# Where VectorE scales the expert weight units within a step of the group part

### What is the reference?

```python
h = _L0_tok_ref(x, kernel, bias)              # convolution of 9 taps, window norm scale, tanh, bias, relu
h = h + attn(_layernorm(h))                   # k, v, q; decayed outer-product state; output layer
h = h + ffn(_layernorm(h))                    # 8 experts, top 2
...
def kan_linear(x, base_w, spline_w, scaler, grid):
    base = jax.nn.silu(x) @ base_w.T
    sb = b_splines(x, grid)
    spline = jnp.einsum('nic,oic->no', sb, spline_w * scaler[..., None])
    return base + spline
```

### Which lines change?

In VectorE's program for a step of the group part, the calls `weight(0)` to `weight(4)` stood between pieces of the groups' work. Now all five stand together at the end of the step, behind `dve_h2`. The same 48 units are scaled with the same instructions in the same order; the programs of the other engines are the same text, SyncE's stores and loads still follow each unit as it is scaled.

```diff
--- before.py
+++ after.py
@@ -1138,13 +1138,10 @@
                     dve_wsq(dve, g1, par)
                 if g3 is not None:
                     dve_x2(dve, g3, par)
-                weight(0)
                 if g1 is not None:
                     dve_wscale(dve, g1, par)
-                weight(1)
                 if g2_ is not None:
                     dve_v(dve, g2_, 1 - par)
-                weight(2)
                 if g3 is not None:
                     dve_logits(dve, g3, par)
                     dve_max(dve, g3, par)
@@ -1155,7 +1152,6 @@
                     dve_hot(dve, g3, par)
                     dve_chosen(dve, g3, par)
                     dve_gates(dve, g3, par)
-                weight(3)
                 if g3 is not None:
                     dve_place(dve, g3, par)
                 if g1 is not None:
@@ -1166,7 +1162,8 @@
                     dve_xn(dve, g1, par)
                 if g2_ is not None:
                     dve_h2(dve, g2_, 1 - par)
-                weight(4)
+                for i in range(WPS):
+                    weight(i)
 
             steps(step, dve)
```

### What does the profiler show before the change?

The page is one execution under the profiler, slowest core; times in us unless marked ns, Lnnn a source line. Parts: engine busy times, 40 slices in busy tenths (PEclk is TensorE's granted clock), DMA queues, the critical chain, the costliest instruction groups (busy, mean ns, idle before and its releaser), DMA issues.

```text
span 1075.3 us, 27350 instructions
## 1 busy us (share of the span) xinstructions
PE 983.5 (91%) x8138; PEld 953.9 (89%) x8138; DVE 877.5 (82%) x1873; ACT 609.2 (57%) x1417; POOL 304.8 (28%) x259
## 2 busy tenths in 40 slices
PE   5897888616999999999999999999999999999994
PEld 4776777516999999999999999999999999999994
DVE  3686676754999989999899988999889998899964
ACT  1121121106777667776677766777677766777642
POOL 3347777560011221112221221111211212212122
PEclk9787787557999999999999999999999999999998
DMA  8777778656100010000010566300010000000000
GB/s 323 273 272 274 261 269 302 238 165 211 52 14 10 10 12 10 12 10 10 10 14 10 185 204 213 100 10 10 10 12 12 10 10 11 11 12 10 7 9 8
DMA packets 57076, 96.96 MB, mean 90 GB/s; under 512 B 9240, under 2 KB 38136, under 8 KB 57048
## 3 DMA queue, kind: packets, MB, share of 16 engines
q1 hardware_dynamic: 42296, 88.20, 24.1%
q0 software_dynamic: 14752, 8.44, 5.8%
HBM read 269.43 MB, written 35.97 MB: 284 GB/s over the span
## 4 chain that ended last, share of the span: by engine, by line
PE 78%; POOL 10%; issue 6%; DVE 4%; DMA 1%; ACT 1%; SPq 0%; POOLq 0%; DVEq 0%
PE bank L895 49%; PE bank L907 24%; POOL routed L549 6%; PE bank L339 1%; DVE xn L604 1%; PE bank L327 1%; POOL y L511 1%; PE bank L325 1%; POOL hb L527 1%; PE bank L884 1%; POOL rstd L534 1%; POOL rstd L518 1%; DVE feat_mid L1297 0%; DMA xs<-x 0%; POOL wnorm L505 0%
## 5 line engine op out<-in xcount | busy, mean ns | idle before, releaser
L895 PE MATMUL bank<-feat_in,wb 128*128 128x128 f32 x4752 | 544.1, 276 | 2.4 <-DVE feat_in L1257 2.4
L895 PEld LDWEIGHTS bank<-feat_in,wb 128*128 128x128 f32 x4752 | 538.6, 193 | 2.7 <-DVE feat_in L1257 2.7
L907 PE MATMUL bank<-wb,feat_mid 128*128 128x128 f32 x2376 | 277.9, 276 | 7.2 <-DVE feat_mid L1303 7.2
L907 PEld LDWEIGHTS bank<-wb,feat_mid 128*128 128x128 f32 x2376 | 272.0, 193 | 7.8 <-DVE feat_mid L1303 7.8
L1093 POOL DMA_INDIRECT out<-ye,tag x66 | 122.9, 1863 | 490.4 <-ACT ye L1021 459.0
L994 ACT ACTIVATE g<-bank 128x256 f32<-128x256 f32 x66 | 25.3, 384 | 233.5 <-PE bank L895 233.5
L1297 DVE SCALAR_TENSOR_TENSOR feat_mid<-u_mid,p_mid 128x256 f32<-128x256 f32 x264 | 94.5, 421 | 2.3
L1101 POOL DMA_DIRECT2D tag<-routed x66 | 37.3, 565 | 180.6 <-DMA out<-ye,tag 168.2
L962 ACT ACTIVATE dist_mid<-u_mid 128x256 f32<-128x256 f32 x264 | 87.4, 404 | 1.4 <-DVE u_mid L1265 1.4
L1283 DVE TENSOR_TENSOR a_mid<-a_mid,m_mid 128x1024 f32<-128x1024 f32 x66 | 80.7, 1223 | 1.0 <-ACT a_mid L1012 1.0
L1291 DVE SCALAR_TENSOR_TENSOR p_mid<-a_mid,z_mid 128x1024 f32<-128x1024 f32 x66 | 80.7, 1222 | 0.1
(11 more groups left out here) (127 smaller groups left out, 1077.7 us busy)
## 6 DMA issues: line engine op xcount, KB each, us to landing
wb<-w_scaled SPq DMA_DIRECT2D x396, 512.0 KB
wst<-wraw SPq DMA_DIRECT2D x48, 576.0 KB, 7.1
wb<-wbase SPq DMA_DIRECT2D x396, 64.0 KB
w_scaled<-wst SPq DMA_DIRECT2D x48, 512.0 KB, 5.6
xr<-routed SPq DMA_DIRECT2D x66, 64.0 KB, 1.8
xs<-x SPq DMA_DIRECT2D x8, 250.0 KB, 5.0
out<-h SPq DMA_DIRECT2D x8, 234.0 KB
tag<-routed POOLq DMA_DIRECT2D x66, 1.0 KB, 2.0
```

The source lines that it names most:

```text
L895: mm = pe.matmul(hid_ps[p][k // 2][:, k % 2, :], wb[k][:, c, :], feat_in[p][:, c, :], start=(c == 0), stop=(c == KC - 1))
L907: mm = pe.matmul(y_ps[p], feat_mid[p][:, c, f, :], wb[4 + f][:, c, :], start=(f == 0 and c == 0), stop=(f == 1 and c == KC - 1))
```

### How long did it take before?

| what | value |
|---|---|
| median of 3 runs | 1080.11 us (1076.9 to 1085.25) |
| the profiled execution: its time, its span | 1076.98 us, 1075.3 us |
| PE, DVE, ACT, POOL busy over the whole span | 91%, 82%, 57%, 28% |
| line 315, the 48 scalings (DVE) | 58.6 us busy, mean 1230 ns |
| line 549, the 64 scatter issues (POOL) | 75.4 us busy, mean 1178 ns, 18.8 us idle ahead of them |
| 92 to 115 us: PE, DVE, ACT, POOL busy | 17.60, 15.84, 5.03, 16.89 of 23.00 us |
| the same stretch: granted clock, DMA share | 0.76, 0.72 |
| 276 to 299 us (experts): PE, DVE, ACT, POOL busy | 21.36, 22.20, 17.71, 2.50 of 23.00 us |

### Faster or slower?

The edit cost 2.0% of the run time.

| | before | after |
|---|---|---|
| median | 1079.07 us (1076.9 to 1085.25, 4 runs) | 1102.29 us (1098.28 to 1103.59, 4 runs) |
| ratio | | 1.0199, 95% interval 1.0149 to 1.025 |
| the profiled execution, its span | 1076.98 us, 1075.3 us | 1098.28 us, 1096.6 us |
| DVE, POOL busy, share of the span | DVE 82%, POOL 28% | DVE 80%, POOL 27% |
| the 64 scatter issues | 75.4 us, mean 1178 ns | 68.2 us, mean 1065 ns |

The account below looks back on a forecast made before the run. A ring through VectorE and GpSimd bounds a group-part step. Losses of 7 us in three steps, 4 to 5 us in the four ahead and some 4 us in the last, together 15 us, gave most likely 1095 us, range 1086 to 1102.

Parts of the forecast that it names:

- the term for the first four steps: Group part, the four steps ahead, where fewer scatters give anything back: 4 to 5 us lost, from the same 5.8 us.
- the transfers: DMA gets bursts of five stores and loads, but a step leaves it time to drain them; no loss was counted.
- The step of the ring: VectorE and GpSimd, wsq to next wsq: 1.5 to first issue, issues 10.2, to end of ve 9.2, units 5.8; 26.7 us.
- The three steps that the sum took from rows: Group part, 100.36 to 173.43 us: 0.8 us more for the first step, 3.1 us for each of the next two; 7 us.
- The last steps: End of the group part: units stand ahead of the last x2, so of the last group's places and scatters; some 4 us lost.
- The relief of GpSimd: Eight scatter issues without units beside them should take 10.2 us instead of 12.7; 2.5 us a step won back.
- The strongest way to the other side: GpSimd wins back over 2.5 us a step, next wsq's waits absorb more burst; about 1080 us; within 1% had chance 0.24.

### Why was the prediction right in its direction and too small in its size?

The kernel went from 1079.07 us to 1102.29 us. The forecast was 1095 us, with 1102 as the top of its range; the measured time is 0.3 us above it. The path was the right one; the term for the first four steps was too small, and the transfers were left out of it.

**The main cause** is that VectorE's time for the five units came to stand where nothing hides it. The step of the group part that has scatters is a ring through two engines: VectorE's `wsq` (of the window norm), GpSimd's `wnorm`, eight scatter issues and bias of `y`, VectorE's `h`, `xn`, `h2` and `ve`, and the next `wsq`. Between `ve` and the next `wsq` TensorE's window sums take about 2.6 us, which hid the one unit that stood there. Five take 5.8 us in one piece, and `wsq` starts when they end. With a quarter of each unit scaled, the difference between "at the end" and "spread" fell from 23.2 us to 8.1 us, so some 15 us are VectorE's time for the units. And it isn't a price for each unit moved: with two at the end (2.35 us, inside the window sums) the kernel took 1077.8 us, with three (3.49 us) 1081.4 us, with all five 1102.3 us, where the kernel before took 1078.5 to 1079.5 us.

**The step of the ring was sized rightly.** Forecast was 26.7 us: 1.5 to the first issue, 10.2 for the issues, 9.2 to the end of `ve`, 5.8 for the units. Measured was 26.31 us: 1.49, 10.02, 9.18 (122.29 to 131.47) and 5.62. The 10.2 is a slip: eight issues of 0.97 us and the seven gaps of 0.30 us between them make 9.9 us. The three steps that the sum took from rows were to lose 7 us and lost 6.0 (73.07 us before, 79.03 after). The last steps were to lose 4 us and lost 3.4 by the end of the last scatter issue, 5.2 by the time the first rows reached TensorE.

**The relief of GpSimd was real and small.** In the step of before from 100.36 us, the four scatter issues that ran beside a unit took 2.07, 1.25, 1.62 and 1.76 us, the other four 0.97 or 0.98. After the change the eight take 10.0 us in place of 12.7. Each of the four ended 0.84 to 0.91 us after the unit beside it, somewhat less than an undisturbed issue's length. And two steps later an issue that had started first was not held up:

```profile
101.76 1.22 DVE L315 SCALAR_TENSOR_TENSOR wst<-wst 128x1024 f32<-128x1024 f32 x1
101.82 2.07 POOL L549 DMA_INDIRECT routed<-rows,pos  x1
...
152.29 1.05 POOL L549 DMA_INDIRECT routed<-rows,pos  x1 [0.23 <-issue]
152.48 1.22 DVE L315 SCALAR_TENSOR_TENSOR wst<-wst 128x1024 f32<-128x1024 f32 x1
```

This looks like blocking, not sharing. The Trainium skill, "SBUF — State Buffer", section "SBUF: two separate sides", has VectorE and GpSimd take a shared port pair as an exclusive lock for a whole instruction, whichever starts first, where the VectorE operation has two inputs in SBUF (as a unit has) and the GpSimd operation reads SBUF. By that rule, the trace agrees, with 2.07 us for the issue that came second and 1.05 us for the one that came first. The strongest way to the other side, that this relief would balance the burst, is what happens with two units at the end (ratio 0.9977) and nearly so with three (1.0018, 0.9992 to 1.0044); with five it gives back 2.7 us in the step from 100.36 us, and the burst puts 3.1 us more between `ve` and `wsq` (5.62 in place of 2.50).

**The term that was mis-sized** is that of the first four steps: 4 to 5 us forecast, 10.4 us measured at the `wsq` of step 4. It had two holes. Until step 3 there are no scatters, so nothing is given back there: even with `x` in time, the step from `wsq` 1 to `wsq` 2 took 23.14 us where it had taken 20.18, and the three steps from `wsq` 1 to `wsq` 4 took 6.8 us more than before (74.54 against 67.74). That is the larger hole. And the prediction let the transfers off with "a step leaves it time to drain them". It does for the units, but the load of the next `x` stands behind them in SyncE's program: it landed 11.29 us after its issue, TensorE waited 2.76 us for it, and then ran the twenty matmuls of the convolution in 5.45 us in place of 2.91 us. With `x` late the same three steps took 78.14 us, 3.6 us more again. TensorE waited for `x` in later steps as well (1.94 to 3.20 us), and that cost nothing to speak of, as the units end last there. With the load of `x` put ahead of the units' transfers the kernel took 1096.2 us, 6 us less. The Trainium skill, "DMA: Bandwidth & Descriptors", section "Queues, rings and completion order", says that each DMA engine takes the descriptors of one ring in the order of the ring, and all of SyncE's transfers share that row of rings; the trace agrees, by a median of 11.3 us from issue to landing for `x` against 5.0 us before.

**The idle time of VectorE is not a place to put work in one piece.** With all five units in one burst ahead of `h` and not at the end of the step, in a wait that had been 1.4 to 4.4 us in the steps with scatters, the kernel took 1121.1 us. That wait was a difference of two paths: VectorE's own work up to `place`, the operation ahead of it, and GpSimd's work up to `y`. Before, `place` started 10.3 to 13.2 us after `wsq` and `y` was done 14.1 to 15.3 us after it. With the burst ahead of `h`, `y` was done after 12.7 us (88.08 to 100.79), since no unit ran beside the scatters, and `place` started after 12.6 to 15.4 us, so nothing was left of the wait and the burst lay on the ring in full, 5.8 us a step. The earlier `y` alone doesn't do that. In the changed kernel `y` is done as early, 12.6 us after `wsq` (110.78 to 123.42), and `h` still waits 3.5 us for it, because `place` starts 8.9 us after `wsq` (at 119.69). There the burst stands ahead of `wsq`, and TensorE gets through most of the attention's first matmuls during it (they start at 106.69, 4.1 us ahead of `wsq`); with the burst ahead of `h` they start together with `wsq` (87.97 against 88.08).

That kernel has five units' transfers in one burst too, and TensorE waited for `x` nowhere but at the very start. So a burst of transfers needn't cost anything. That it isn't the main cause in the changed kernel is shown by the run with `x` first: the burst is there, no later convolution waits for `x`, and 17 of the 23 us stay.

What stays open: how the 8 us that remain with a quarter of the scaling divide between the late `x` and the units' shortened burst ahead of `wsq`. Putting `x` first was tried with whole units only. Open too is why `x` in time is worth 6.1 us by the medians and some 3.8 us by the timelines of the two profiled executions, and why TensorE's granted clock was lower in some steps than in others with the burst ahead of `h`.

### What carries over to other kernels?

Work that fills an engine's short waits costs little only in pieces that fit the waits: compare the piece with what else ends last at that spot (here 2.6 us of window sums, which hide two units of 1.2 us), and count only what sticks out, once for each turn of the ring. A piece moved in an engine's program also moves the transfers that follow it, so look at what is issued behind them on the same queue. And an idle time is the difference of two paths, which both move when work is moved: check that it is still there in the kernel that you are about to build.

### What did the runs show of the hardware?

TensorE came out of a wait slower. From 39.4 to 43.4 us after the change it was busy 2.61 us of 4.00 at a granted clock of 1.00; then came 2.76 us without matmuls. Busy time and granted clock from 46.2 to 51.6 us, where the late convolution ran:

```profile
46.20:51.60 5.40, 5.40 (x21) 4.44 (x21) 5.04 (x12) 0.58 (x1) 4.66 (x3) 0.50 0.34 110
```

and from 43.4 to 46.2 us before, where it ran with no wait (the columns are the stretch, its length, busy us and instructions of PE, PEld, DVE, ACT and POOL, then granted clock, DMA share and GB/s):

```profile
43.40:46.20 2.80, 2.80 (x24) 2.55 (x23) 1.53 (x10) 0.06 (x1) 2.29 (x3) 1.00 0.99 335
```

A clock of 0.50 is 1.2 GHz, 1.00 is 2.4 GHz. So this late load cost TensorE its wait (2.76 us) and then nearly as much again: 2.54 us, 5.45 less 2.91, for the same twenty matmuls. After the waits of 1.94, 2.69 and 3.20 us in later steps the convolution took 4.92, 5.08 and 5.44 us, where the same convolutions had taken 3.88, 3.91 and 3.42 us before, with no wait for `x` ahead of them.

Also not expected: GpSimd's small `rstd` of the second norm took 1.84 to 2.00 us whenever a unit ran beside it, both before and after, and 1.01 to 1.04 us in the kernel with the units ahead of `h`, where no unit did.
